# Two norms of attention's side work move from VectorE to GpSimd

### Which function is being tuned?

```python
def _layernorm(x, axis=-1, eps=1e-05):
    m = jnp.mean(x, axis=axis, keepdims=True)
    v = jnp.var(x, axis=axis, keepdims=True)
    return (x - m) / jnp.sqrt(v + eps)
...
    x = x + 0.5 * _L0_ffn_ref(_layernorm(x, axis=-1), ...)   # router, top 2 of 8 experts
    x = x + _L0_attn_ref(_layernorm(x, axis=-1), ...)        # 16 heads of 16, rotary, causal softmax
    x = x + 0.5 * _L0_ffn_ref(_layernorm(x, axis=-1), ...)
```

### What does the change do?

`apply_pool` does on GpSimd what `norm_dve` did on VectorE: (x - mean) x reciprocal root, tile by tile. It is called straight behind `norm_pool`, at step 12 for `att` and at step 22 for `r1`; the two calls of `norm_dve` among the steps are removed, with the wait for `sent` (GpSimd raises that semaphore itself, earlier in its own list). The norms outside the steps stay on VectorE.

```diff
+        def apply_pool(pool, s, b, numbered):
+
+            pool.wait_ge(s["rstd"], 1 + b)
+            if numbered:
+                nc.gpsimd.tensor_copy(XN[:, :, D], KC[:, bass.ds(K_ROW + b * TPB, TPB)])
+            for t in range(TPB):
+                nc.gpsimd.tensor_scalar(XN[:, t, 0:D], xb(b, t), mv(0, t, 0), RSTD[:, t:t + 1],
                                         ALU.subtract, ALU.mult).then_inc(s["xn"], 1)
...
             if pre and step == 11:
                 back_dve(dve, b + 1)
                 stats_dve(dve, ln["att"], b + 1)
-            if pre and step == 12:
-                if prev:
-                    dve.wait_ge(rt[1]["sent"], b)
-                norm_dve(dve, ln["att"], b + 1)
             if prev and step == 21:
                 gate(dve, pj["added"], 4 * b)
                 stats_dve(dve, ln["r1"], b - 1)
-            if prev and step == 24:
-                norm_dve(dve, ln["r1"], b - 1, XN, True)
...
                 if pre and step == 12:
                     norm_pool(pool, ln["att"], b + 1)
+                    apply_pool(pool, ln["att"], b + 1, False)
                 if pre and step == 14:
                     bias_pool(pool, b + 1)
                 if prev and step == 22:
                     norm_pool(pool, ln["r1"], b - 1)
+                    apply_pool(pool, ln["r1"], b - 1, True)
```

More of the change, by code:

```diff
@@ L283, in norm_dve @@
                 nc.vector.tensor_scalar(xn[:, t, 0:D], xb(b, t), mv(m, t, 0), RSTD[:, bass.ds(m * TPB + t, 1)],
+                                        ALU.subtract, ALU.mult).then_inc(s["xn"], 1)
+        def apply_pool(pool, s, b, numbered):
[4 more added lines that the diff above has]
+                nc.gpsimd.tensor_scalar(XN[:, t, 0:D], xb(b, t), mv(0, t, 0), RSTD[:, t:t + 1],
                                         ALU.subtract, ALU.mult).then_inc(s["xn"], 1)
```

### Where does the old version spend its time?

The page is one execution under the profiler, slowest core; times in us unless marked ns, Lnnn a source line. Parts: engine busy times, 40 slices in busy tenths (PEclk is TensorE's granted clock), DMA queues, the critical chain, the costliest instruction groups (busy, mean ns, idle before and its releaser), DMA issues. The chain is left out here.

```text
span 1772.1 us, 29482 instructions
## 1 busy us (share of the span) xinstructions
PE 1513.9 (85%) x10048; PEld 1089.5 (61%) x10048; DVE 1104.0 (62%) x2542; ACT 786.1 (44%) x1693; POOL 722.4 (41%) x629
## 2 busy tenths in 40 slices
PE   3528999999983789999989998999963999999996
PEld 3427888888972334435544553453433988888895
DVE  5653444555534868878988798878544555455552
ACT  1122444444422155665666555666632344444441
POOL 2673455555525303500450335031034455555563
PEclk9759999999996689999999999999985999999998
DMA  9337333443214401221122302131013434433441
GB/s 332 124 104 228 91 89 94 95 95 71 45 22 142 125 21 38 90 68 44 36 75 66 117 28 83 56 116 49 26 48 107 108 95 95 95 89 89 95 95 63
DMA packets 129690, 157.18 MB, mean 89 GB/s; under 512 B 15419, under 2 KB 118405, under 8 KB 129488
## 3 DMA queue, kind: packets, MB, share of 16 engines
q1 hardware_dynamic: 104016, 121.70, 21.8%
q0 software_dynamic: 24192, 33.69, 9.9%
q10 hardware_dynamic: 1392, 0.63, 0.2%
HBM read 92.45 MB, written 68.85 MB: 91 GB/s over the span
## 5 line engine op out<-in xcount | busy, mean ns | idle before, releaser
L1011 ACT ACTIVATE PR<-bank 128x512 f32<-128x512 f32 (+3 forms) x768 | 349.9, 491 | 211.5 <-PE bank L1001 156.4
L951 DVE TENSOR_REDUCE MX<-bank 128x1 f32<-128x512 f32 (+3 forms) x608 | 365.6, 654 | 75.1 <-PE bank L940 45.4
L668 POOL DMA_INDIRECT token_sum<-YS,GOAL x120 | 202.2, 1685 | 315.5 <-ACT YS L557 265.8
L582 DVE CAST HH<-GE 128x512 fp32r<-128x512 f32 x256 | 116.3, 454 | 341.2 <-ACT GE L539 338.4
L499 PE MATMUL bank<-W2H,HH 128*128 128x256 f32 x1024 | 292.0, 285 | 20.2 <-DVE HL L584 20.2
L539 ACT ACTIVATE GE<-bank 128x512 f32<-128x512 f32 x256 | 152.3, 600 | 340.6 <-PE bank L486 319.9
L499 PE MATMUL bank<-W2L,HH 128*128 128x256 f32 x1024 | 291.1, 284 | 0.0
L499 PE MATMUL bank<-W2H,HL 128*128 128x256 f32 x1024 | 290.0, 283 | 0.0
L998 PE MATMUL bank<-STQ,STK 99*128 99x512 bf16 (+3 forms) x768 | 247.8, 334 | 17.9 <-ACT PR L1011 13.7
L936 PE MATMUL bank<-STK,STQ 96*128 96x512 bf16 (+3 forms) x768 | 237.1, 346 | 19.5 <-DVE MX L951 14.4
L499 PEld LDWEIGHTS bank<-W2H,HH 128*128 128x128 f32 x1024 | 194.3, 190 | 34.6 <-issue 18.4
(11 more groups left out here) (144 smaller groups left out, 2325.3 us busy)
## 6 DMA issues: line engine op xcount, KB each, us to landing
WRAW<-in_L_ffn_w_dram SPq DMA_DIRECT2D x32, 1024.0 KB, 9.1
XR<-expert_rows SPq DMA_DIRECT2D x32, 518.0 KB, 4.5
qk_parts<-PT SPq DMA_DIRECT2D x32, 384.0 KB, 2.6
STQ<-qk_parts SPq DMA_DIRECT2D x192, 64.0 KB, 2.3
STK<-qk_parts SPq DMA_DIRECT2D x192, 64.0 KB, 2.3
expert_rows<-ZERO SPq DMA_DIRECT2D x16, 518.0 KB, 11.9
token_sum<-X SPq DMA_DIRECT2D x8, 1024.0 KB, 10.4
X<-in_L_attn_x_dram SPq DMA_DIRECT2D x4, 1024.0 KB, 16.3
```

The lines of the kernel that those rows point to most:

```text
L582: nc.vector.tensor_copy(HH[:, f % 4, :], GE[:, f % 2, :]).then_inc(s["h_hi"], 1)
L668: nc.gpsimd.indirect_dma_start(out=acc[ph][:, :], out_offset=bass.IndirectOffsetOnAxis(ap=GOAL[:, k, t:t + 1], axis=0), in_=YS[k][:, t, :] ...
L951: nc.vector.tensor_reduce(rows, o, AX.X, ALU.max).then_inc(at["mx_red"], 1)
L1011: nc.scalar.activation(PR[:, n % (2 * GH), 0:cols], STB[n % 2][:, 0:cols], ACT.Exp, scale=SCORE_SCALE).then_inc(at["exp"], 1)
```

### How long did it take before?

| what | value |
|---|---|
| time, median of 3 | 1780.99 us (1773.23 to 1782.94) |
| the profiled execution's own time | 1773.86 us |
| its span | 1772.1 us |
| busy share of TensorE (matmul) / VectorE / ScalarE / GpSimd over the span | 85% / 62% / 44% / 41% |
| attention, 730 to 1180 us: busy TensorE / VectorE / ScalarE / GpSimd | 416.25 / 376.42 / 279.01 / 142.02 us of 450 |
| instructions of the norm on 128 x 256 (line 283), 730 to 1330 us | 48, mean 444 ns |

### What was expected?

TensorE was taken to bound attention as a whole, VectorE the stretches around the two norms. Gains of 4.5 us (first norm) and 3 us (second) made 7.5 us off 1781: 1774 us, between 1765 and 1784.

### What happened to the run time?

New time over old: 1.005, so close to no change.

The kernel became slower: 1787.57 us median (1783.52 to 1793.79, 12 runs) against 1779.12 us (1768.97 to 1785.71, 12 runs) before. The ratio is 1.005, with a 95% interval of 1.0032 to 1.0069, so 8.5 us by the medians.

The account below looks back on a forecast made before the run.

Parts of the forecast that it names:

- VectorE is relieved of 2.7 us and of 4.7 us: Around the norms, VectorE sheds 2.7 us at the first and 1.1 + 3.6 us at the second, three times each.
- Eight tiles take GpSimd 5 to 6 us: A norm's eight tiles of 256 columns on GpSimd, as eight instructions with one wide input, estimated at 5 to 6 us.
- The rotation has 3.7 us of slack for ScalarE: Behind the second norm: rotation ends at 881.0 us, ScalarE needs it at 884.7 us; block overruns by about 2 us.
- For the first norm GpSimd costs nothing: First norm: GpSimd idles 2.9 us there and outpaces TensorE's two tiles per 3.7 us step; 1.5 us gained, three times.
- The strongest way to the other side: GpSimd over 1 us a tile beside VectorE: rotations 9 us late, ScalarE stalls 5 us, end near 1790 us; slower 0.11.

### Why was the prediction wrong?

It forecast 1774 us, 7.5 us gained, and the kernel took 1787.57 us, 8.5 us more than before.

The main cause of the outcome is the second norm's block of 9.9 us on GpSimd (0.20 + 9.66 us) straight ahead of a rotation that ScalarE needs and of a third part that VectorE needs. In each of the two batches that have rotations ScalarE stood about 6 us and VectorE 10 us for GpSimd, and TensorE 7.24 us behind them. With this norm alone on GpSimd the kernel took 1787.11 us, 7.4 us above before. With the same eight instructions on the same engine, spread between the rotations, and the bias behind them ten steps later, it took 1769.42 us; a kernel with the same late bias and the norm on VectorE took 1770.88 us. Placed there, the norm costs no more than on VectorE.

- *VectorE is relieved of 2.7 us and of 4.7 us.* Right: its busy time fell by 26.2 us, where three times 7.4 make 22.2. That VectorE holds TensorE up at the second norm is right too: before the change TensorE stood 2.47 us there for an eviction that VectorE did behind the norm. But the relief was worth nothing where VectorE then waited longer for GpSimd. Where it did not wait, with the norm's tiles spread between the rotations, steps 24 to 26 show 3.9 and 2.9 us won; in the whole time no gain over the norm on VectorE is seen (1769.42 against 1770.88 us).

- *Eight tiles take GpSimd 5 to 6 us, by a two-input instruction of eight times the width that took 4.5 us.* This is the term that was mis-sized. One tile took 1.22 us (1212 to 1237 ns in all 48), eight 9.7 us. The time per column of one wide sum did not carry over to eight short instructions with two scalars for each partition; which property of them costs was not tried. A nearer row was overlooked: the trace before has GpSimd subtractions of two inputs at the very size of a tile, shown below, 0.97 and 0.94 us each by the mean, so an estimate from them is 7.5 to 7.8 us for eight, and an overrun near 4 us in place of 2. It was not VectorE at work beside the tile: for about 6 us of the second block VectorE stood still, and the tile took the same. The Trainium skill's page "GPSIMD Engine Reference" (4.1, Engine selection) sets GpSimd beside VectorE for elementwise work and says that "1-input is roughly line-rate"; the trace disagrees, if VectorE's rate is meant, 1.22 us against VectorE's 0.41 us for the same instruction, three times as long. The same page of the Trainium skill (3.1, Elementwise — side-by-side cycle accounting) has 4497 ns for a sum of 2048 columns; this agrees with the bias here, 4.52 us.

```profile
L603 POOL TENSOR_TENSOR W1L<-WRAW,W1H 128x256 fp32r<-128x256 f32 x112 | 108.6, 969 | 0.0
L606 POOL TENSOR_TENSOR W2L<-WRAW,W2H 128x256 fp32r<-128x256 f32 x112 | 105.6, 942 | 44.4 <-ACT W2H L519 44.1
```

- *The rotation has 3.7 us of slack for ScalarE, and the block overruns them by about 2 us.* The mechanism was right; the overrun was 6.08 us, from 9.9 us less the slack. When the third part was put ahead of the block, so that ScalarE's wait was the only one for GpSimd, it was 7.51 us, TensorE stood 6.62 us, and the kernel still took 1783.72 us, 4 us above before.

- *Nothing was said of VectorE's own wait.* Before the change its shuffle at 882.57 us came 0.5 us after GpSimd's third part had ended at 882.09 us, so it had next to no slack. After the change it waited 10.02 us, and the row maxima behind it with it. The prediction's sum put this wait at nothing without a reason. By the steps it adds little: with ScalarE's wait alone steps 24 to 26 lost 4.9 and 6.0 us in the two batches, with both waits 5.2 and 6.5 us. Whether VectorE's wait alone would cost as much was not run.

- *For the first norm GpSimd costs nothing, since it delivers two tiles faster than a step asks for them.* True of the later pairs, false of the first: TensorE waited 1.83 us, and batches 1 and 2 fell back by 1.6 us. VectorE had delivered the first pair in 0.7 us, GpSimd needs 2.4 us. With the first two tiles on VectorE and six on GpSimd no pair waited, and the kernel took 1765.09 us. But this did not make the loss: with the first norm alone on GpSimd, first pair included, it took 1777.26 us, not above before (interval of the ratio 0.9942 to 0.9995).

- *The strongest way to the other side: over 1 us a tile, rotations 9 us late, ScalarE stalled 5 us, an end near 1790 us.* This is what happened, 1.22 us, 9.9 us and 6.08 us, though not because VectorE worked beside it. Nothing in the rows spoke against it, and the 0.94 to 0.97 us of the subtractions spoke for it; the forecast went by the price of a wider instruction.

### What carries over to other kernels?

Before work moves to an engine with much idle time, look at what stands behind the new place in that engine's own order, and who waits for it: that GpSimd was busy for only 41% of the span said nothing of the 3.7 us and 0.5 us of slack that decided here. The same instructions cost 7 us as a block ahead of shared work, and no more than on VectorE in the gaps behind it (there with the bias ten steps later in both kernels); and the first piece that a consumer takes can be left on the quick engine while the slow one makes the rest. Price an instruction by a row of its own kind; where there is none, by one of its own size, and let the range hold twice the estimate.

### What did the runs show of the hardware?

- A GpSimd instruction with two scalars for each partition took 1.22 us on 128 x 256 float32, while subtractions of two inputs of that size took 0.73 to 1.32 us in the kernel before (0.94 and 0.97 us by the mean of the two lines), and a sum of two inputs over 2048 columns 4.5 us, 0.56 us for each 256. So one wide input in place of two did not make the instruction cheaper, and a wide instruction is a poor price for narrow ones.
- TensorE's granted clock fell to 1.2 GHz in its standstill of 7.24 us after the change: mean 0.66 over 5.80 us of it, and still 0.52 over the 5.66 us of work behind. So part of a wait's price is paid after it has ended. A short standstill at the same place was followed by different clocks in two executions: mean 0.88 over 14 us around the 2.47 us before, 1.00 around the 2.51 us with the first norm alone on GpSimd.
- One profiled execution can't show a gain of a few us. The bias moved by ten steps made the kernel 8.9 us faster by the medians, and its one profiled execution had an attention that was 1.7 us longer. The shared first norm won 14.6 us by the medians and about 5 us by its steps, since the kernel before was profiled 5.8 us below its median and this one 3.5 us above its own. What the bias's 8.9 us come from is open.
